# Slot attention: small scalings moved off VectorE, sigmoids computed as tangents, four instruction lists reordered

### What is the reference?

```python
q = short_conv(h @ Wq, cq); k = short_conv(h @ Wk, ck)    # four taps, then silu
v = short_conv(h @ Wv, cv); w = short_conv(h @ Ww, cw)
w = l2norm(w)                                  # w * rsqrt(sum(w*w) + 1e-6)
g = log_sigmoid(h @ Wf1 @ Wf2)
beta = sigmoid(h @ Wb)
...
gt = exp(g_t)                                  # = sigmoid of the gate's product
Sk = Sk * gt + k_t * (beta * w_t)              # step by step over a sequence
Sv = Sv * gt + (beta * w_t) * v_t
a = softmax((q_t @ Sk) * SCALE)
o_t = a @ Sv
...
# o is normalized (rms, 1e-5), times norm_w, times sigmoid(h @ Wg1 @ Wg2 + bg2), then @ Wo
```

### Which lines change?

- The scaling of the softmax's scores goes into the scaling of the key-query products and out of the exponential: the maximum is reduced with its sign turned, and no operation scales it.
- The epsilons of the two norms are applied on GpSimd, as products or sums with constant tiles.
- sigmoid(x) becomes (tanh(x/2) + 1)/2. For the decay gate ScalarE does a tangent and then an affine copy. For the output gate the +1 stands in VectorE's product, where norm_w stood; norm_w, halved, is multiplied into the output weights by GpSimd, once per head.
- The lists of all four engines stand in a new order, with waits to match.

The diff, cut to its core (side a and the new order's core; side b is alike):

```diff
# TensorE
+                        pe.wait_ge(onorm_a_by_dve, m * 2 + 1)
                         if gq == 0:
-                            pe.wait_ge(out_weights_dma, hq * 16 + 16)
-                        pe.wait_ge(onorm_a_by_dve, m * 3 + 1)
+                            pe.wait_ge(out_weights_by_pool, hq + 1)
                         for j in range(4):
                             last = nc.tensor.matmul(PS[2 + j // 2][:, (j % 2) * 256:(j % 2) * 256 + 256], tile(SGa[:, :], j), WO[:, :], start=True, stop=True)
...
# VectorE
-                        nc.vector.reduce_max(mxa[:, :], tiles(PS[3][:, :]), AX.X).then_inc(softmax_a_by_dve, 1)
-                        dve.wait_ge(softmax_a_by_dve, m * 2 + 1)
-                        nc.vector.tensor_scalar(nmxa[:, :], mxa[:, :], -SCALE, None, ALU.mult).then_inc(softmax_a_by_dve, 1)
+                        nc.vector.reduce_max(nmxa[:, :], tiles(PS[3][:, :]), AX.X, negate=True).then_inc(softmax_a_by_dve, 1)
...
-                        nc.vector.scalar_tensor_tensor(SGa[:, :], SGa[:, :], NW[:, 0:1], PS[2][:, :], ALU.mult, ALU.mult).then_inc(onorm_a_by_dve, 1)
+                        nc.vector.scalar_tensor_tensor(SGa[:, :], SGa[:, :], 1.0, PS[2][:, :], ALU.add, ALU.mult).then_inc(onorm_a_by_dve, 1)
...
-                        dve.wait_ge(onorm_a_by_pool, m * 2 + 1)
-                        nc.vector.tensor_scalar(den2a[:, :], den2a[:, :], 1e-5, None, ALU.mult).then_inc(onorm_a_by_dve, 1)
...
-                        dve.wait_ge(wnorm_a_by_act, n * 1 + 1)
-                        nc.vector.tensor_scalar(ssa[:, :], ssa[:, :], 1e-6, None, ALU.add).then_inc(wnorm_a_by_dve, 1)
...
# ScalarE
-                            last = nc.scalar.activation(tile(CAa[:, :], j), tile(PS[3], j), ACT.Exp, bias=nmxa[:, j:j + 1], scale=SCALE, accum_out=dena[:, j:j + 1])
+                            last = nc.scalar.activation(tile(CAa[:, :], j), tile(PS[3], j), ACT.Exp, bias=nmxa[:, j:j + 1], accum_out=dena[:, j:j + 1])
...
-                        nc.scalar.activation(GWVa[:, 0:512], PS[3][:, :], ACT.Sigmoid).then_inc(sigmoid_a_by_act, 1)
+                        nc.scalar.activation(GWVa[:, 0:512], PS[3][:, :], ACT.Tanh, scale=0.5).then_inc(tanh_a_by_act, 1)
+                    if before:
+                        nc.scalar.activation(SGb[:, :], PS[6][:, :], ACT.Tanh, bias=BG[:, at(hq)], scale=0.5).then_inc(sigmoid_b_by_act, 1)
+                    if within:
+                        act.wait_ge(tanh_a_by_act, n + 1)
+                        nc.scalar.activation(GWVa[:, 0:512], GWVa[:, 0:512], ACT.Copy, scale=0.5, bias=0.5).then_inc(sigmoid_a_by_act, 1)
...
-                            last = nc.scalar.activation(tile(CAa[:, :], j), tile(PS[0], j), ACT.Copy, scale=c4a[:, j:j + 1])
+                            last = nc.scalar.activation(tile(CAa[:, :], j), tile(PS[0], j), ACT.Copy, scale=csa[:, j:j + 1])
...
# GpSimd
+                nc.gpsimd.tensor_scalar(BG[:, :], BG[:, :], 0.5, None, ALU.mult).then_inc(halved_by_pool, 1)
+                nc.gpsimd.tensor_scalar(NW[:, :], NW[:, :], 0.5, None, ALU.mult).then_inc(halved_by_pool, 1)
...
+                        nc.gpsimd.tensor_tensor(den2a[:, :], dena[:, :], dena[:, :], ALU.mult).then_inc(onorm_a_by_pool, 1)
+                        pool.wait_ge(onorm_a_by_pool, m * 3 + 1)
+                        nc.gpsimd.tensor_tensor(den2a[:, :], den2a[:, :], EPSO[:, :], ALU.mult).then_inc(onorm_a_by_pool, 1)
...
+                        pool.wait_ge(wnorm_a_by_act, n + 1)
+                        nc.gpsimd.tensor_tensor(ssa[:, :], ssa[:, :], EPSW[:, :], ALU.add).then_inc(wnorm_a_by_pool, 1)
+                        pool.wait_ge(wnorm_a_by_pool, n * 4 + 1)
+                        nc.gpsimd.tensor_tensor(ssa[:, :], ssa[:, :], NEGHALF[:, :], ALU.pow).then_inc(wnorm_a_by_pool, 1)
+                        pool.wait_ge(wnorm_a_by_pool, n * 4 + 2)
+                        nc.gpsimd.tensor_tensor(c4a[:, :], ssa[:, :], BETA2[:, tiles_of(h, gp * 8 + 0)], ALU.mult).then_inc(wnorm_a_by_pool, 1)
+                    if before:
+                        pool.wait_ge(onorm_a_by_dve, m * 2 + 2)
+                        if gq == 0:
+                            pool.wait_ge(out_weights_dma, hq * 16 + 16)
+                            nc.gpsimd.tensor_tensor(WO[:, :], WO[:, :], NW[:, 0:1].to_broadcast([128, 256]), ALU.mult).then_inc(out_weights_by_pool, 1)
                         nc.gpsimd.tensor_tensor(r4a[:, :], r0a[:, :], NEGHALF[:, :], ALU.pow).then_inc(onorm_a_by_pool, 1)
...
+                        nc.gpsimd.tensor_tensor(csa[:, :], c4a[:, :], SCALES[:, :], ALU.mult).then_inc(wnorm_a_by_pool, 1)
```

More of the change, by code:

```diff
@@ L800, in gsa @@
         NEGHALF = sb("neghalf", [128, 4])
+        EPSO, EPSW, SCALES = sb("epso", [128, 4]), sb("epsw", [128, 4]), sb("scales", [128, 4])
         BETA2 = BETA[:, :, :].rearrange("p h i -> p (h i)")
@@ L1105, in pair @@
                     if within:
+                        if before:
+                            pe.wait_ge(sigmoid_a_by_act, n * 2)
                         if gp == 0:
                             pe.wait_ge(proj_w_dma, h * 16 + 16)
-                        if before:
-                            pe.wait_ge(sigmoid_a_by_act, m * 2 + 2)
                         for c in range(2):
@@ L1117, in pair @@
                         last.then_inc(read_b_by_pe, 1)
+                    if before:
+                        pe.wait_ge(turned_a_by_act, m * 6 + 4)
+                        pe.wait_ge(masked_a_by_pool, m * 7 + 4)
+                        pe.wait_ge(level_a_by_dve, m * 6 + 2)
+                        for e in range(2):
+                            last = nc.tensor.matmul(tile(PS[0][:, 0:256], e), tile(LTa[:, 0, :], e), tile(AMa[:, 2, :], e), start=True, stop=True)
+                        last.then_inc(slots_a_by_pe, 1)
                     if within:
@@ L1124, in pair @@
                     if before:
[L1125 to L1129, removed]
                         pe.wait_ge(masked_a_by_pool, m * 7 + 5)
@@ L1172, in pair @@
                     if within:
+                        if before:
+                            pe.wait_ge(level_a_by_dve, n * 6 - 1)
                         if gp == 0:
                             pe.wait_ge(proj_k_dma, h * 16 + 16)
-                        if before:
-                            pe.wait_ge(level_a_by_dve, m * 6 + 5)
                         for c in range(2):
@@ L1212, in pair @@
                     if within:
+                        pe.wait_ge(conv_a_by_dve, n * 9 + 3)
+                        if before:
+                            pe.wait_ge(softmax_a_by_act, n * 2)
                         if gp == 0:
                             pe.wait_ge(gate_f_dma, h * 16 + 16)
-                        pe.wait_ge(conv_a_by_dve, n * 9 + 3)
-                        if before:
-                            pe.wait_ge(softmax_a_by_act, m * 2 + 2)
                         nc.tensor.matmul(PS[3][:, :], WFG[:, 0:128], F1T[:, gp * 1024 + 0:gp * 1024 + 0 + 512], start=True, stop=True).then_inc(gated_a_by_pe, 1)
@@ L1266, in pair @@
                         last.then_inc(read_a_by_pe, 1)
+                        pe.wait_ge(turned_b_by_act, m * 6 + 4)
+                        pe.wait_ge(masked_b_by_pool, m * 7 + 4)
+                        pe.wait_ge(level_b_by_dve, m * 6 + 2)
+                        for e in range(2):
+                            last = nc.tensor.matmul(tile(PS[4][:, 0:256], e), tile(LTb[:, 0, :], e), tile(AMb[:, 2, :], e), start=True, stop=True)
+                        last.then_inc(slots_b_by_pe, 1)
                     if within:
@@ L1271, in pair @@
                     if before:
[L1272 to L1276, removed]
                         pe.wait_ge(masked_b_by_pool, m * 7 + 5)
@@ L1316, in pair @@
                         pe.wait_ge(silu_a_by_act, n * 4 + 4)
+                        if before:
+                            pe.wait_ge(onorm_a_by_dve, n * 2)
                         for j in range(4):
@@ L1479, in pair @@
                         nc.vector.tensor_tensor(TMPa[:, 0, :], PS[0][:, 0:256], Ga[:, 4, :], ALU.mult).then_inc(level_a_by_dve, 1)
+                    if within:
+                        dve.wait_ge(conv_a_by_dve, n * 9 + 2)
+                        nc.vector.scalar_tensor_tensor(seqs(CWV[:, :])[:, :, 3:64], seqs(flat(PSA[:, 2:2 + 2, :]))[:, :, 0:61], WCV[:, 8:9],
+                                                       seqs(CWV[:, :])[:, :, 3:64], ALU.mult, ALU.add).then_inc(conv_a_by_dve, 1)
+                    if before:
                         dve.wait_ge(slots_a_by_pe, m * 6 + 6)
@@ L1523, in pair @@
                     if before:
-                        dve.wait_ge(slots_b_by_act, m * 1 + 1)
+                        dve.wait_ge(softmax_a_by_act, m * 2 + 1)
+                        for j in range(4):
```

(51 more changed lines are left out.)

304 lines of the change are left out of this document (148 added, 156 removed).

### Where does the old version spend its time?

One profiled execution on the slowest core, in us unless ns is written; L12 is line 12 of the kernel. 1 busy time (PEld: TensorE's weight loads), 2 busy tenths in 40 slices (PEclk: granted clock), 3 DMA queues, 4 the chain that ended last, 5 costly groups with the idle time before them and its releaser, 6 DMA issues. The chain is left out here.

```text
span 5121.6 us, 113480 instructions
## 1 busy us (share of the span) xinstructions
PE 4927.6 (96%) x37926; PEld 3636.5 (71%) x37926; DVE 4230.1 (83%) x10048; ACT 3733.4 (73%) x9700; POOL 2307.0 (45%) x2976
## 2 busy tenths in 40 slices
PE   7999999999999999999999997979999989989899
PEld 4777777777777777777777776868756667778666
DVE  4999999999999999999999995869722378868423
ACT  4999999999999999999999995748713444446233
POOL 2555555555556565655555553741133200011332
PEclk9999999999999999999999998989999999999999
DMA  5500000000000000000000001010012471010225
GB/s 170 173 3 8 6 3 8 7 2 8 7 3 7 7 4 6 8 6 3 8 6 3 8 1 33 17 35 2 24 73 90 135 248 61 2 47 22 87 96 164
DMA packets 178268, 204.34 MB, mean 40 GB/s; under 512 B 28683, under 2 KB 165772, under 8 KB 177040
## 3 DMA queue, kind: packets, MB, share of 16 engines
q1 hardware_dynamic: 161840, 159.07, 10.2%
q0 software_dynamic: 12960, 34.63, 1.8%
q10 hardware_dynamic: 2880, 3.10, 0.2%
HBM read 157.95 MB, written 114.16 MB: 53 GB/s over the span
## 5 line engine op out<-in xcount | busy, mean ns | idle before, releaser
L471 ACT ACTIVATE sl<-PSA 128x512 f32<-128x512 f32 x58 | 34.6, 597 | 253.6 <-PE PSA L172 249.0
L1900 POOL TENSOR_TENSOR gsa_qkb<-gsa_qkb,gsa_tmpb 128x256 f32<-128x256 f32 x64 | 47.7, 745 | 316.3 <-DVE gsa_tmpb L1555 316.3
L1863 POOL TENSOR_TENSOR gsa_qka<-gsa_qka,gsa_tmpa 128x256 f32<-128x256 f32 x64 | 47.6, 744 | 312.1 <-DVE gsa_tmpa L1422 312.1
L274 DVE TENSOR_TENSOR hidden<-sl,PSA 128x512 f32<-128x512 f32 x60 | 41.2, 686 | 173.9 <-ACT sl L471 164.8
L1857 POOL TENSOR_TENSOR gsa_qkb<-IDENT,gsa_dcolb 128x512 f32<-128x512 f32 x64 | 66.5, 1039 | 187.4 <-DVE gsa_dcolb L1379 187.4
L1895 POOL TENSOR_TENSOR gsa_qka<-IDENT,gsa_dcola 128x512 f32<-128x512 f32 x64 | 66.5, 1040 | 184.3 <-DVE gsa_dcola L1517 184.3
L1111 PE MATMUL PSA<-XT,gsa_wa 128*128 128x512 f32 x256 | 123.2, 604 | 9.8 <-DMA gsa_wa<-in_w_heads 7.9
L415 DVE COPY ffn0b_hT<-PSA 128x256 f32<-128x256 f32 x71 | 30.2, 425 | 122.8 <-PE PSA L213 121.1
L415 DVE COPY ffn1b_hT<-PSA 128x256 f32<-128x256 f32 x71 | 30.1, 425 | 121.3 <-PE PSA L213 119.6
L548 POOL DMA_INDIRECT results<-ffn1b_Y,ffn1b_XI x71 | 69.8, 983 | 119.6 <-ACT ffn1b_Y L494 115.6
L548 POOL DMA_INDIRECT results<-ffn0b_Y,ffn0b_XI x71 | 69.5, 979 | 118.6 <-ACT ffn0b_Y L494 113.0
(11 more groups left out here) (853 smaller groups left out, 19369.6 us busy)
## 6 DMA issues: line engine op xcount, KB each, us to landing
pairs<-in_blank SPq DMA_DIRECT2D x2, 35904.0 KB, 128.9
ffn0b_XS<-pairs SPq DMA_DIRECT2D x71, 132.0 KB
ffn1b_XS<-pairs SPq DMA_DIRECT2D x71, 132.0 KB
gsa_wa<-in_w_heads SPq DMA_DIRECT2D x64, 128.0 KB, 2.1
X<-in_x SPq DMA_DIRECT2D x8, 512.0 KB, 8.0
mlstm_CX<-in_ctx SPq DMA_DIRECT2D x32, 128.0 KB, 2.1
ffn0b_WGU<-results SPq DMA_DIRECT2D x8, 512.0 KB, 5.2
ffn0b_WD<-results SPq DMA_DIRECT2D x8, 512.0 KB, 6.0
```

### What were the times without the change?

| what | value |
| --- | --- |
| time, median of 3 runs | 5095.83 us (5094.69 to 5101.16) |
| span of the profiled execution | 5121.6 us |
| busy over the span: PE, VectorE, ScalarE, GpSimd | 4927.6, 4230.1, 3733.4, 2307.0 us |
| a product of the output weights, 128x256 (L1157) | 383 ns, x512 |
| a sum of 128x256 on GpSimd (L1900) | 745 ns, x64 |

### What happened to the run time?

| kernel | median | runs |
| --- | --- | --- |
| before, on the same chip | 5096.96 us | 5094.69 to 5101.16 |
| after | 5272.03 us | 5269.35 to 5273.23 |

A forecast was written before the change was run, and what follows sets the result against it. VectorE's list was taken to bound the slot attention stage, TensorE close behind; 137 us saved less 55 (15 for stops, about 40 for late scaling) gave 82 us, so 5012 us, between 4955 and 5060 eight times in ten.

The forecast's parts named there:

- VectorE sets the pace, TensorE close behind it: Slot attention stage: VectorE, busy 795.84 of 800 us, sets the pace; TensorE reads 796.15 us, but its records overlap.
- TensorE's own floor, 44.5 us: Slot attention stage: from gaps between starts, TensorE could run a pair in about 44.5 us instead of 46.7.
- The small operations cost their rows, 0.60, 0.40 and 0.07 us twice in a pair, 137 us in all: VectorE: removing negative scaled maximum, squared denominator's scaling and norms' addition saves 2.1 us a pair, 137 us over 64 pairs.
- GpSimd has room for what it takes over: Slot attention stage: GpSimd, busy 467.27 of 800 us, has room for the operations moved from VectorE.
- Tangents share the exponential's table, and ScalarE has room for the copies: ScalarE: a shared table removes two loads, 2.6 us a pair, against two copies of about 0.6 us; otherwise 1.2 us busier.
- The late scaling of the weights costs 2.5 to 3 us a head, 40 us: TensorE's output product waits for GpSimd's weight scaling behind norm and power, 2.5 to 3 us in 16 heads, about 40 us.
- The sum takes off 15 us for pauses that no longer hide, and gives the new order no cost: VectorE's new list runs as long as TensorE's, so stops of either no longer hide: 15 us taken off the saving.
- The slower way: the new orders make engines wait for each other 2.5 us more a pair, and the time is near 5120 us: In-order engines wait about 2.5 us more a pair, eating the savings: near 5120 us; chance of slower by over 0.2%, 0.07.

### Why was the prediction wrong?

**The main cause is the new order of the four lists.** With all new operations in the old order, and GpSimd's scaling of the output weights at an earlier place in its list, the kernel took 5022.8 us, 76 us less than the kernel before; with the same operations and the same early scaling in the new order it took 5202.6 us. The order costs 180 us, about 2.8 us in each of the stage's 64 pairs (a pair is two groups of 512 tokens). The rest of the loss is the scaling of the weights at its late place, 69 us: moving it ahead brought 5272.0 down to 5202.6.

Below, a wait behind GpSimd is time in which an instruction of VectorE had started and was held until a running GpSimd instruction ended; the profile shows it as busy time.

- *VectorE sets the pace, TensorE close behind it.* Held. A wait of VectorE taken away showed in the time (below), and the two fastest kernels, at 45.3 and 45.4 us a pair on average, had TensorE 799 to 800 of 800 us busy. The estimate of TensorE's own floor, 44.5 us, is not contradicted, but no kernel's average went below 45.3.
- *The small operations cost their rows, 0.60, 0.40 and 0.07 us twice in a pair, 137 us in all.* Too large. With just these six left out, the kernel before went from 5099 to 5012 us, 87 us. The scaling of four elements took 0.69 us because a GpSimd instruction was running (it ended at 1407.89, the scaling at 1407.92), while an equally small addition took 0.16. Part of such a wait passes to the next operation with its inputs in SBUF: the decays that follow grew from 0.41 to 0.63 and 0.67 us, 31 of the 50 us that are missing. The other 19 may lie with TensorE, 799.88 of 800 us busy there; no run separates that. That this kernel took 5012 us, the very number of the forecast, is chance: it has no other part of the change.
- *GpSimd has room for what it takes over.* Held for the work: in the old order the kernel with everything that the change adds took only 11 us more than the one with the six left out. But free time on GpSimd says nothing of what its instructions hold up while they run.
- *Tangents share the exponential's table, and ScalarE has room for the copies.* Held: table loads of 1.28 us fell from six to four a pair, and ScalarE's busy time from 3733 to 3654 us. This is what the Trainium skill's page "ScalarE: Activation LUTs" (Table sets: the hidden batching unit) says of these two functions; the trace agrees, with no load between the exponential and the tangent.
- *The late scaling of the weights costs 2.5 to 3 us a head, 40 us.* The wait was sized well, 2.71 us, its price not: 69 us, 4.3 us a head. Behind the wait TensorE's granted clock was 0.68, and its next eight products took 2.73 us against 1.89.
- *The sum takes off 15 us for pauses that no longer hide, and gives the new order no cost.* This step failed: the order cost 180 us. The prediction took the old order's smoothness, VectorE 795.84 of 800 us busy, as a given of the list's length. In truth that busy time held 4.1 us a pair of waiting behind GpSimd, and where such waits fall is decided by which instructions stand side by side. In the old order the new operations wait 1.57 us a pair; in the new one 4.39, with 1.85 us of idle time where there was 0.66. Cutting ten of GpSimd's mask products from 256 to 4 columns, in the new order, took 1.80 us of these waits and 1.72 us off the pair, 110 us in all: they are on the path.
- *The slower way: the new orders make engines wait for each other 2.5 us more a pair, and the time is near 5120 us.* The kind of loss is what happened, and it had a chance of 0.07. Its size was near, 2.1 us a pair more than before (0.3 behind GpSimd, 1.85 idle). Its time was not, 5120 against 5272 us, as it counted the whole 137 us as saved and left out the late scaling.

Which places of the order lose how much stays open. Putting TensorE's projection of v back ahead of two short products gave 5210 us, no gain, and GpSimd's old list among the other three new ones 5379 us. Of the 180 us, the waits behind GpSimd are shown to matter by the cut products; VectorE and GpSimd carry 127 and 117 us more of busy time in the new order for the same instructions. How much of the idle time is cause, and how much consequence, no run separates.

### What carries over to other kernels?

A tiny operation with a long row can be a wait, not work: before pricing its removal, look at what the other engines were doing at that moment (here GpSimd), and expect part of the wait to pass to the next such operation. When a change comes with a new order, price the two apart: here the operations, with the weights scaled early, were worth 76 us and the order cost 180, and a busy share near 100% told nothing of how much of it was waiting. Work done once in a loop (here once a head) needs a place in the list that was free in that very pass; a scaling of 0.64 us at a late place stopped TensorE for 2.71 us.

### What did the runs show of the hardware?

VectorE's operations with all inputs in SBUF stop until GpSimd's running product or sum of 128x256 or 128x512 ends: the same product of 128x256 on VectorE took 0.41, 0.77, 0.95 or 1.16 us, and two that had taken 0.77 and 0.95 took 0.41 where GpSimd's instruction beside them was cut short. The convolutions, which read PSUM, and the maximum over PSUM show no such spread: a convolution of 128x504 took 0.72 to 0.74 us and the maximum 0.67 to 0.71, beside GpSimd's wide instructions too. GpSimd waits as well: in the kernel after, its masked products took 0.73 us alone and mostly 0.91 to 0.93 when started beside such an operation. The Trainium skill's page "SBUF — State Buffer" (Who interferes with whom) says that VectorE instructions with two SBUF inputs, and some single-input ones in their fast modes, contend with GpSimd for a shared port, and that whoever is second blocks until the first is done; the ends of the rows of 128x256, about 0.28 us apart, agree. GpSimd's powers over four elements, 1.0 to 1.13 us long and with both inputs in SBUF, do not: VectorE's products of 128x256 that started while one ran took 0.40 to 0.45 us before the change.

A wait of 2.7 us was followed by a stretch of 5.3 us with TensorE's granted clock at 0.68, a mixture of its two levels of 1.2 and 2.4 GHz; before the wait and behind that stretch the clock was 1.00. The first eight products in that stretch took 0.8 us longer than before the change.
